# Fused attention of two kinds: key loads and row maxima placed at other steps

## The edit

The pass's job "first" (batch 1) keeps the loads of the first half of A's keys for batch 0; the second half and A's values are loaded by a new job "second" in batch 3. Batch 0's A lays its 120 "mb" units out evenly over steps 6 to 31, where they had stood from step 10 on at up to 6 a step; the "fa" jobs move with them. In B, the two loads of the next batch's A keys (1.5 MB each) are issued in steps 22 and 30 where they had been issued in steps 14 and 22.

```diff
--- before.py
+++ after.py
@@ -39,7 +39,7 @@
 STORES = ("cq", "qk0", "kt0", "kb", "qk1", "kt1", "qk2", "qk3")
 RING = 4
 COS_PARTS = 8
-SILENT = ("x", "t", "ln", "root", "inv", "cq", "first", "cosroot", "cos", "draw")
+SILENT = ("x", "t", "ln", "root", "inv", "cq", "first", "cosroot", "cos", "draw", "second")
 PRIMED = 1
 RS_AT, RT_AT, RV_AT, RX_AT = 5, 11, 14, 19
 PO_B, PO_A = (45, 47, 53, 55), (13, 14, 15, 16)
@@ -67,7 +67,7 @@
     s += [("root", b + 1)] if more else [("cosroot", 6)]
     s += [("qk0", b, 0), ("qk0", b, 1), ("cq", b)]
     s += [("inv", b + 1)] if more else []
-    s += [("first",)] if b == 1 else []
+    s += [("first",)] if b == 1 else [("second",)] if b == 3 else []
     s += [("cosroot", b - 2)] if b in (2, 4, 6) else []
     s += [("kt0", b, 0), ("kt0", b, 1)] + (q[2:4] if more else []) + [("kb", b, 0), ("kb", b, 1)]
     s += [("va", b), ("qk1", b, 0), ("qk1", b, 1)]
@@ -134,6 +134,21 @@
 UNITS, FA = unit_slots()
 
 
+def first_slots(begin):
+
+    stream = [u for k in range(STEPS_A) for u in UNITS[k] if u[0] == "mb"]
+    units, ends, n = [[] for _ in range(STEPS_A)], [[] for _ in range(STEPS_A)], STEPS_A - begin
+    for i, u in enumerate(stream):
+        k = begin + i * n // len(stream)
+        units[k].append(u)
+        if i % (4 * NC) == 4 * NC - 1:
+            ends[k + 1].append(("fa", "b", u[1]))
+    return units, ends
+
+
+UNITS0, FA0 = first_slots(6)
+
+
 def lay(step, units, fa, sizes, behind):
 
     i, n = sizes[0], sizes[0] + sizes[1]
@@ -172,9 +187,8 @@
         for c, at in enumerate(PO_A):
             s[at][2].append(("po", 4 + c))
     for k in range(STEPS_A):
-        units = [u for u in UNITS[k] if not first or u[0] == "mb"]
-        fa = [j for j in FA[k] if not first or j[1] == "b"]
-        sizes = (2, 1) if units and units[0][0] == "ma" else (2, 0) if k in PO_A else (3, 0)
+        units, fa = (UNITS0[k], FA0[k]) if first else (UNITS[k], FA[k])
+        sizes = (2, 1) if units and units[0][0] == "ma" else (2, 0) if k in PO_A and not first else (3, 0)
         lay(s[k], units, fa, sizes, False)
     return s
 
@@ -694,11 +708,13 @@
                 wait_apart(sp, sel_in, 2 * HA * 16)
                 wait_apart(sp, zeros_in, 2 * 16)
                 wait_apart(sp, ones_out, 16)
-                for name in ("cq", "kt0", "kb", "kt1"):
+                for name in ("cq", "kt0", "kb"):
                     stored(0, name)
                 load_c(0)
                 load_a(0, 0)
                 load_kb(0)
+            elif kind == "second":
+                stored(0, "kt1")
                 load_a(0, 1)
                 wait_apart(sp, va_out[0], 16)
                 load_va(0)
@@ -738,9 +754,8 @@
 
         def a_steps(n, b, before):
             for k in range(STEPS_A):
-                for _, kind, g in FA[k]:
-                    if before or kind == "b":
-                        shift(n, kind, g, a_spot(n, b, ("fa", kind, g)))
+                for _, kind, g in FA[k] if before else FA0[k]:
+                    shift(n, kind, g, a_spot(n, b, ("fa", kind, g)))
                 if not before:
                     if k == 0:
                         for i in range(2):
@@ -802,9 +817,9 @@
                         load_c(n)
                         load_kb(n)
                         load_va(n)
-                    if k == 14:
+                    if k == 22:
                         load_a(n, 0)
-                    if k == 22:
+                    if k == 30:
                         load_a(n, 1)
                     if k > 5 * NC and k % NC == 2:
                         freed(b, k // NC - 5)
```

## The program it belongs to

```python
def reference(x, ...):
    xn = layernorm(x)
    return x + A(xn) + Bf(xn)

def A(h):                       # latent attention, 8 heads, 128 + 32 dims
    c_q, c_kv = h @ W_DQ + b_DQ, h @ W_DKV + b_DKV          # 32 each
    q = concat(c_q @ W_UQ + b_UQ, c_q @ W_QR + b_QR)        # per head
    k = concat(c_kv @ W_UK + b_UK, h @ W_KR + b_KR)
    v = c_kv @ W_UV + b_UV
    return softmax(q @ k.T / sqrt(160)) @ v @ W_O + b_O

def Bf(h):                      # 16 heads of 16 dims, keys masked by a token class
    q, k, v = h @ W_qkv
    pos = normalised_cosine(q[5:], g) > 0.9     # extremes over all batches
    # 5 register tokens attend under both masks and take the mean;
    # every other token attends to the registers and the tokens of its class
    return softmax(where(mask, q @ k.T * 16 ** -0.5, -inf)) @ v @ W_proj + b_proj
```

## Baseline

| what | from the page |
|---|---|
| TensorE matmul busy | 2778.8 us, 95% |
| VectorE busy | 2203.8 us, 76% |
| ScalarE busy | 1761.9 us, 60% |
| GpSimd busy | 1187.5 us, 41% |
| row maxima, VectorE, line 1538 | 3037 of 681 ns |
| sums of probabilities, GpSimd, line 889 | 192 of about 4.57 us |
| loads of A's keys, KA<-kt_d | 48 of 512 KB, 8.1 us to landing |
| chain that ended last | TensorE 72%, VectorE 21%, transfers 1% |

### Profiler output for the unedited kernel

The page is one execution under the profiler, slowest core; times in us unless marked ns, Lnnn a source line. Parts: engine busy times, 40 slices in busy tenths (PEclk is TensorE's granted clock), DMA queues, the critical chain, the costliest instruction groups (busy, mean ns, idle before and its releaser), DMA issues.

```text
span 2914.7 us, 45214 instructions
## 1 busy us (share of the span) xinstructions
PE 2778.8 (95%) x16834; PEld 1264.0 (43%) x16834; DVE 2203.8 (76%) x4048; ACT 1761.9 (60%) x2143; POOL 1187.5 (41%) x424
## 2 busy tenths in 40 slices
PE   7899989999999999999999999999999999999997
PEld 5555534434443444444433444344434444344432
DVE  4566638788887788778878888878877887888880
ACT  3444445775467645775467646864577547754684
POOL 3323249214850088016721385118701672148411
PEclk9999989999999999999999999999999999999999
DMA  5855464234212520234122421352023412342001
GB/s 190 259 215 187 166 175 78 51 63 77 54 30 61 95 54 26 69 60 70 40 51 62 75 57 30 68 90 60 20 67 62 70 40 51 70 76 50 21 18 38
DMA packets 132636, 225.51 MB, mean 77 GB/s; under 512 B 52642, under 2 KB 83266, under 8 KB 130224
## 3 DMA queue, kind: packets, MB, share of 16 engines
q1 hardware_dynamic: 132416, 222.62, 31.4%
HBM read 143.70 MB, written 78.59 MB: 76 GB/s over the span
## 4 chain that ended last, share of the span: by engine, by line
PE 72%; DVE 21%; ACT 3%; issue 2%; DMA 1%; POOL 1%; SPq 0%; POOLq 0%; ACTq 0%; DVEq 0%
PE O L1266 21%; DVE mx L1538 17%; PE M L1178 15%; PE S L1248 7%; PE M L1172 7%; PE S L1245 7%; PE M L1224 2%; PE M L1132 2%; PE M L1226 2%; PE M L1215 2%; PE M L1150 1%; PE M L1191 1%; PE M L1146 1%; ACT PT L1019 1%; DVE QB L1519 1%
## 5 line engine op out<-in xcount | busy, mean ns | idle before, releaser
L1538 DVE TENSOR_REDUCE mx<-M 128x1 f32<-128x512 f32 x3037 | 1899.6, 681 | 389.4 <-PE M L1178 266.3
L1019 ACT ACTIVATE PTx<-S 128x1024 f32<-128x1024 f32 x768 | 744.4, 1022 | 461.3 <-PE S L1245 286.6
L1019 ACT ACTIVATE PT<-S 128x1024 f32<-128x1024 f32 x768 | 745.0, 1023 | 311.8 <-PE S L1245 151.1
L1178 PE MATMUL M<-KB,QB 50*128 50x512 f32 x2048 | 660.8, 479 | 33.5 <-DVE mx L1538 10.2
L889 POOL TENSOR_TENSOR SUM<-SUM,PTx 128x2048 f32<-128x2048 f32 x128 | 585.2, 4572 | 27.2 <-POOL SUM L889 22.2
L1178 PEld LDWEIGHTS M<-KB,QB 50*128 50x128 f32 x2048 | 278.8, 184 | 618.0 <-DVE mx L1538 316.5
L1248 PE MATMUL S<-QB,KB 52*128 52x512 f32 x2048 | 439.9, 427 | 4.0 <-ACT PT L1019 2.2
L1172 PE MATMUL M<-KA,QA 98*128 98x512 f32 x989 | 371.0, 446 | 14.6 <-DVE mx L1538 4.9
L889 POOL TENSOR_TENSOR SUM<-PT 128x2048 f32<-128x2048 f32 x64 | 292.2, 4566 | 170.7 <-ACT PT L1019 138.1
L1245 PE MATMUL S<-QA,KA 114*128 114x512 f32 (+1 forms) x1024 | 315.4, 417 | 9.6 <-ACT PT L1019 9.4
L1172 PEld LDWEIGHTS M<-KA,QA 98*128 98x128 f32 x989 | 169.5, 188 | 260.2 <-issue 120.3
(11 more groups left out here) (208 smaller groups left out, 1925.2 us busy)
## 6 DMA issues: line engine op xcount, KB each, us to landing
KA<-kt_d SPq DMA_DIRECT2D x48, 512.0 KB, 8.1
QB<-qk_d SPq DMA_DIRECT2D x192, 128.0 KB
KB<-qk_d SPq DMA_DIRECT2D x192, 128.0 KB
qk_d<-QB SPq DMA_DIRECT2D x16, 1024.0 KB, 4.2
kt_d<-QB SPq DMA_DIRECT2D x16, 1024.0 KB, 4.0
RB<-recb_d SPq DMA_DIRECT2D x64, 256.0 KB
vb_d<-VB SPq DMA_DIRECT2D x8, 1536.0 KB, 5.8
VB<-vb_d SPq DMA_DIRECT2D x8, 1536.0 KB, 9.3
```

What stands on the lines that cost most here:

```text
L1019: nc.scalar.activation(probs(k)[:, 2 * pair:2 * pair + 2, :], Sg[pair][:, :].rearrange("p (j s) -> p j s", j=2), ACT.Exp, scale=SCALE_A if ...
L1178: done = mm(m[:, :], QB[rows, 2 * q + a, at:at + P], KB[rows, 2 * q + a, keys], start=True, stop=True)
L1538: v.tensor_reduce(mx[:, g % 2, unit, kh:kh + 1], m[:, :], AX.X, ALU.max).then_inc(free, 1)
```

## Timing with the edit

Change in run time: -0.39%.

| | median | lowest to highest | runs |
|---|---|---|---|
| before | 2919.52 us | 2913.47 to 2929.81 | 19 |
| after | 2909.58 us | 2901.43 to 2918.62 | 19 |

The ratio is 0.9961, 95% interval 0.995 to 0.9973; the medians differ by 9.9 us. The profiled execution of the kernel after took 2912.52 us with a span of 2910.7 us, 4.0 us under that of before. The time is near the 2910 us that were forecast, but its parts are not near theirs: one came out as forecast, one with the other sign, and one that was counted as zero is the largest gain.

The account below looks back on a forecast made before the run. No arithmetic changes, so only idle time was summed, with GpSimd the bound in batch 0's A: 8 us from the pass, 7 us from that A and zero from B's loads, 15 to 16 us off 2925.47 us, gave 2910 us (2899 to 2920 us).

Parts of the forecast that it names:

- The pass: In the pass, batch 1's store behind A's key loads: moving half to batch 3 nearly ends TensorE's stall, 8 us saved.
- Batch 0's A: In batch 0's A, maxima from step 6 start 14 us earlier while GpSimd sets the pace; 7 us saved.
- faster by over 0.5%: Whole kernel: the outcome of a time more than 0.5% shorter, given chance 0.53.
- The bound: Batch 0's A: GpSimd's 24 sums end near 522 us instead of near 531 us, at most 9 us saved.
- The loads in B: B's later loads of A's keys: counted as zero, since the chain there runs over TensorE and VectorE, not transfers.
- The rival for slower: Seven B stages: later key loads ahead of maxima's shifts and stores cost 4 us each, about 2940 us; slower 0.03.

## Afterwards

### Why the total was right and two of its three parts were wrong

The forecast was 2910 us, 15.5 us under the 2925.47 us then known, and the kernel takes 2909.58 us. Against the kernel before on the same occasions the medians differ by 9.9 us, and the ratio is 0.9961 (0.995 to 0.9973), or 11 us. About 15 us had been forecast, with "faster by over 0.5%" as the likelier outcome; it came within 0.5%. That the time itself was hit is luck: the kernel before turned out 6 us faster than the 2925.47 us that the forecast started from, and a loss and a gain that it did not have nearly cancel. The gain is the sum of two gains and a loss, each measured by itself: the pass's split load 0.9972, the later loads in B 0.9953, the earlier maxima 1.0039. The main cause of the gain is the place of the loads of A's keys in B: with them alone moved from steps 14 and 22 to steps 22 and 30 the kernel took 2909.00 us, 0.9953 of the time before, or 13.7 us less.

**The pass: right.** The step was that a store in batch 1 stands behind 3 MB of key loads, that TensorE loses about 7 us to it, and that half the loads fit into batch 3's slack; 8 us were counted. With this part alone the kernel took 0.9972 of the time, about 8 us less (4 to 13 us by the interval). TensorE's work from 100 to 110 us of the span rose from 3.0 to 9.9 us, and the granted clock, 0.50 after the stall before, stayed at 1.00.

**Batch 0's A: wrong in sign.** The step was that maxima from step 6 on fill time in which GpSimd's sums set the pace, for 7 us. The loads of B's first keys that these units need were named as a reason to take off 2 us; they decided the sign. From the first load's issue to the last part's landing 25.5 us passed, TensorE reached the first unit about 16 us too early, and in an engine that works in order the scores behind it waited too: ScalarE idled 19.25 us and GpSimd 11.77 us. This part alone made the kernel slower, 1.0039 of the time before or 11.4 us. With the whole change but the maxima from step 10 on, the wait was 0.94 us and the kernel took 2898.28 us, 11.3 us less than the changed one, as much as the part had cost. The bound was misread as well: the 5.78 us of GpSimd's work from 525 us on were taken for sums, so that the last sum seemed to end at 531 us; its row in the timeline is at 522.54 us and it ends at 527.1 us, so about 5 us and not 9 us could be had, and the even layout without the wait won none of it that shows. The row (timeline of GpSimd, kernel before):

```profile
522.54 4.58 POOL L889 TENSOR_TENSOR SUM<-SUM,PTx 128x2048 f32<-128x2048 f32 x1 [0.58 <-POOL SUM L889]
```

**The loads in B: wrong, and the largest part.** The step was that their place is free, since the chain of waits there runs over TensorE and VectorE and not over transfers. The chain had 2% of the span for "issue", and that was passed over: in batches 1, 3 and 5 TensorE stood 2.60, 2.88 and 1.78 us for nothing shown, amid the register tokens' short matmuls, while the key load had filled the transfer engines, and after the stall the granted clock read 0.53 and 0.62. With the loads moved, B's steps 16 to 24 take 19.8 us in every batch; before they took up to 25.4 us.

Why a load holds an engine that waits for no data is told by the packets of the kind "instruction": 133 of them, 2.18 MB in all on one queue, or 16.4 KB each. The Trainium skill, page "Runtime: NRT & Kernel Launch", section "Terms", says that an engine's instruction memory is refilled in 16 KiB blocks; the packets in the profile agree with that, 16.4 KB each. The trace has 34,223 instructions of TensorE, matmuls, weight loads and its sequencer's own, so one packet to 257 of them. Counted in the trace, the three stalls lie 7936 instructions apart, 31 times 256, and with both loads, 3 MB, in step 14 seven stalls of about 1 us or more lie 15 or 16 times 256 apart. TensorE goes on 1.3 to 1.7 us after such a packet has ended, in all 15 stalls of this kind of over 1.3 us in the four profiled kernels with loads in step 14. In batch 1 the packet started 6.3 us after TensorE had passed the place 256 instructions earlier; with the loads in steps 22 and 30 alone it started 0.85 us after it, and TensorE did not stand. So TensorE ran out of instructions, because the load held their packet back; no row names the packet as what ended the wait, but the places, the times and the moved load leave little room for another reading. Why the packet starts so late beside the load is not shown.

This also says why the place matters. In batches 1, 3 and 5 the 256 instructions before the stall's place take 6.2 us when nothing holds them, in the even batches 7.0 to 7.4 us, and where the loads now stand 18 us or more (kernel with the loads in B alone moved), so that a packet that starts 5 or 6 us after its place was passed holds TensorE only in the first. With 3 MB in step 14 the longer burst brought stalls to the even batches too and 0.25% more time, but the single stall grew no longer: the packets started up to 6.4 us after their place, before up to 6.5 us.

**The rival for slower** (the later loads stand ahead of the shifts' stores and cost 4 us in each of seven stages) did not come about with 1.5 MB a step, but the mechanism is real: with both loads in step 22 the kernel took 2977.78 us, since the shifts' store took 14.37 us to land and VectorE then stood 7.9 us (batch 0) for denominators that SyncE had issued too late.

### What to carry to other kernels

Before work is moved to an earlier step, look up when its operands land, not when its engine is idle: an in-order engine that meets the work too early holds everything behind it, here 16 us for units that were to fill gaps. A large load has a cost that the chain of waits names only as "issue"; compare equal stages of a loop with each other (19.8 against 25.4 us here), and keep bursts away from stretches of many short instructions, whose own transfers then come late. Where one queue issues loads and also waits for small stores, the size of a burst ahead of such a store decides, not its mean rate: 1.5 MB showed no cost, 3 MB cost 8 to 10 us a batch.

### What the hardware showed that was not expected

- A 1.5 MB load in step 14 stalled TensorE for 2.6 and 2.9 us at matmuls that waited for no data; with the granted clock of 0.53 to 0.62 behind the stall (read in batch 1), batches 1 and 3 lost 5.6 and 4.4 us.
- The stalls lie whole multiples of 256 TensorE instructions apart, and each ends 1.3 to 1.7 us after a 16.4 KB instruction packet has ended; beside a load that packet started 5.0 to 6.5 us after TensorE had passed the place 256 instructions earlier, without one 0.8 to 1.6 us after it.
- Doubling the load did not lengthen the stalls of the batches that had them but brought new ones: the excess of B's steps 16 to 24 over 19.8 us summed to 9 to 19 us over the batches in three profiled kernels with 1.5 MB in step 14, and to 24 us in the one with 3 MB.
- A 16 KB store behind 3 MB of loads on the same queue took 14.37 us to land.
